# Transposing the FFN's quantised x by DMA in place of TensorE and ScalarE

## The diff under test

For half tiles 4 to 31 the 8 matmuls of TensorE and the two casts of ScalarE go, and SyncE issues one DMA transpose from xi_t to xqT_t for each. It waits for the quantised half tile (v_xq) and for the end of the FC block that last read xqT_t (t_fc). FC waits for both transposes of its tile; VectorE waits for the transpose of half tile n - 1 before it writes xi_t again. The inverse DFTs at the end of the program stay in their places, under a changed condition.

```diff
--- before.py
+++ after.py
@@ -182,6 +182,7 @@
     t_wtr = sem("t_wtr")
     s_wev = sem("s_wev")
     xa_ld = sem("xa_ld")
+    xt_tr = [sem("xt_tr0"), sem("xt_tr1")]
     v_xfree = sem("v_xfree")
     v_xq = sem("v_xq")
     t_xtr = sem("t_xtr")
@@ -446,6 +447,8 @@
         for i in range(NT):
             if i + 2 < NT:
                 load_x(e, 2 * i + 4)
+            if i >= 1 and i + 1 < NT:
+                tr_x(e, 2 * i + 3)
             if i >= 1:
                 n = 2 * i - 2
                 load_hm(e, n + 1)
@@ -456,12 +459,20 @@
                 load_x2(e, n + 3)
             if i + 2 < NT:
                 load_x(e, 2 * i + 5)
+                tr_x(e, 2 * i + 4)
         load_hm(e, NSUB - 1)
         store_out(e, NSUB - 2)
         store_out(e, NSUB - 1)
         e.wait_ge(out_st[0], 16 * NSUB // 2)
         e.wait_ge(out_st[1], 16 * NSUB // 2)
 
+
+    def tr_x(e, n):
+        e.wait_ge(v_xq, n + 1)
+        e.wait_ge(t_fc, 16 * (n // 2))
+        a = n % 2
+        e.dma_start(out=tok3(xqT_t.ap(), TT)[:, :, 128 * a:128 * a + 128],
+                    in_=xi_t.ap(), transpose=True).then_inc(xt_tr[a], 16)
 
     def load_hm(e, n):
         k, a = n // 2, n % 2
@@ -861,7 +872,7 @@
 
 
     def xtr_ps(n):
-        return psB.ap() if n < 4 else psA.ap()
+        return psB.ap()
 
     def pe_xtr(e, n):
         e.wait_ge(v_xq, n + 1)
@@ -876,7 +887,11 @@
         last.then_inc(t_xtr, 1)
 
     def pe_fc(e, i):
-        e.wait_ge(s_xev, 2 * i + 2)
+        if i < 2:
+            e.wait_ge(s_xev, 2 * i + 2)
+        else:
+            e.wait_ge(xt_tr[0], 16 * (i - 1))
+            e.wait_ge(xt_tr[1], 16 * (i - 1))
         if i == 0:
             e.wait_ge(s_lo, 4)
         for q in range(16):
@@ -943,15 +958,10 @@
                 break
             pe_proj_chunk(e, i, 0)
             pe_proj_chunk(e, i, 1)
-            if i + 2 < NT:
-                e.wait_ge(s_gelu, 16 * i + 32)
-                pe_xtr(e, 2 * i + 4)
-            else:
+            if i + 2 >= NT:
                 pe_irfft(e, 2 * i)
             pe_proj_chunk(e, i, 2)
-            if i + 2 < NT:
-                pe_xtr(e, 2 * i + 5)
-            else:
+            if i + 2 >= NT:
                 pe_irfft(e, 2 * i + 1)
             pe_proj_chunk(e, i, 3)
 
@@ -1041,8 +1051,10 @@
         e.tensor_reduce(am32.ap(), blk3(xa_t.ap()), axis=AX.X, op=AluOpType.max,
                         apply_absolute_value=True)
         dve_scales32(e)
-        if n >= 1:
+        if 1 <= n <= 4:
             e.wait_ge(t_xtr, n)
+        elif n > 4:
+            e.wait_ge(xt_tr[(n - 1) % 2], 16 * ((n - 1) // 2 - 1))
         xi = xi_t.ap().bitcast(I16)
         e.tensor_tensor(blk3(xi), blk3(xa_t.ap()), bc32(am32.ap()),
                         op=AluOpType.mult).then_inc(v_xfree, 1)
@@ -1520,8 +1532,6 @@
             if i + 2 < NT:
                 act_xn(e, 2 * i + 4)
                 act_xn(e, 2 * i + 5)
-                act_xev(e, 2 * i + 4)
-                act_xev(e, 2 * i + 5)
         for n in range(NSUB - 4, NSUB):
             act_th(e, n)
```

## The program it belongs to

```
x = hidden_states                       # (8, 4096, 1024) f32
xn = layernorm(x)
# spectral branch: rfft of 64-token chunks; low bins: block-causal attention,
# high bins: causal depthwise conv, gelu, pointwise, gate; then irfft
s = attn_ref(xn, ...)
# block_quant: per 32 elements of K, exponent of the largest, 3 bits of mantissa
h = block_quant(xn) @ block_quant(w_fc).T + b_fc       # 1024 -> 4096
y = block_quant(gelu(h)) @ block_quant(w_proj).T + b_proj   # 4096 -> 1024
out = x + s * silu(y)
```

## The kernel as it stood

| | |
|---|---|
| time, median of 3 runs | 1477.84 us (1474.41 to 1544.27) |
| profiled execution, span of its slowest core | 1471.7 us (cores 1453.4 to 1471.7) |
| busy: TensorE, VectorE, ScalarE | 1279.7, 1018.5, 691.0 us |
| 28 of the 32 half tiles' transposes (line 873, into psA), from 598.3 to 1351.5 us | 224 matmuls |
| stretch 860 to 920 us: TensorE, VectorE, ScalarE busy | 60.00, 43.15, 30.30 us |
| the same stretch: granted TensorE clock, DMA share | 1.00, 0.22 |

### Its profile

The page is one execution under the profiler, slowest core; times in us unless marked ns, Lnnn a source line. Parts: engine busy times, 40 slices in busy tenths (PEclk is TensorE's granted clock), DMA queues, the critical chain, the costliest instruction groups (busy, mean ns, idle before and its releaser), DMA issues.

```text
span 1471.7 us, 24798 instructions; the slowest of 8 cores (1453.4 to 1471.7 us)
## 1 busy us (share of the span) xinstructions
PE 1279.7 (87%) x8592; PEld 831.7 (57%) x8592; DVE 1018.5 (69%) x1418; ACT 691.0 (47%) x1308; POOL 52.6 (4%) x91
## 2 busy tenths in 40 slices
PE   2879888976354689999999999999999999999976
PEld 1445545543232367667577577576675675775732
DVE  7478768568588436776767767767767767767663
ACT  6545645423455266356355264363462553653600
POOL 3400101000000000000000000000000000000000
PEclk9989999999555798999999999999999999999988
DMA  8976754865675390121121121221211211211202
GB/s 201 219 202 183 193 174 168 170 198 168 213 271 203 101 307 2 34 96 44 58 87 55 62 86 38 79 73 37 94 58 48 90 51 58 87 51 51 72 32 76
DMA packets 49032, 165.21 MB, mean 112 GB/s; under 512 B 6413, under 2 KB 8526, under 8 KB 44814
## 3 DMA queue, kind: packets, MB, share of 16 engines
q1 hardware_dynamic: 37214, 136.11, 28.4%
q0 software_dynamic: 11696, 27.53, 8.9%
HBM read 132.94 MB, written 42.21 MB: 119 GB/s over the span
## 4 chain that ended last, share of the span: by engine, by line
PE 69%; DVE 10%; DMA 9%; DVEq 5%; issue 3%; ACT 2%; SPq 1%; POOL 0%; another core or an unknown queue 0%; ACTq 0%; POOLq 0%
PE psA L893 30%; PE psB L911 28%; DMA gow<-gwT 3%; DMA hg_s<-Hg 3%; PE psA L752 2%; PE psB L781 2%; DVE wq L1013 1%; DVEq L1194 1%; PE psB L928 1%; DMA xa_t<-x 1%; PE psA L610 1%; DMA wst<-wpjP 1%; DVE Hg L1264 1%; DVEq L1000 1%; DVEq L1237 1%
## 5 line engine op out<-in xcount | busy, mean ns | idle before, releaser
L893 PE MATMUL psA<-xqT_t,WfcT 128*128 128x256 bf16 x4096 | 460.4, 275 | 7.8 <-ACT xqT_t L1464 4.9
L893 PEld LDWEIGHTS psA<-xqT_t,WfcT 128*128 128x128 bf16 x4096 | 403.4, 99 | 66.8 <-issue 8.5
L911 PE MATMUL psB<-WpjT,hq_t 128*128 128x512 bf16 x1920 | 421.7, 379 | 0.0
L911 PEld LDWEIGHTS psB<-WpjT,hq_t 128*128 128x128 bf16 x1920 | 186.7, 98 | 216.7
L1474 ACT ACTIVATE h_t<-psA,bfc_t 128x256 f32<-128x256 f32 x512 | 215.0, 473 | 194.8 <-PE psA L893 188.7
L1061 DVE TENSOR_TENSOR acc_t<-acc_t,ab_t 128x512 bf16<-128x512 bf16 x224 | 95.3, 425 | 149.3 <-ACT ab_t L1485 140.8
L1083 DVE TENSOR_TENSOR hq_t<-h_t,rsb_t 128x2048 int16<-128x2048 f32 x64 | 146.5, 2289 | 63.0 <-PE psB L911 60.6
L1485 ACT ACTIVATE ab_t<-h_t 128x512 bf16<-128x512 f32 x256 | 160.3, 632 | 5.4 <-DVE acc_t L1061 5.4
L1490 ACT ACTIVATE xa_t<-xa_t,nmr_t,rstd_t 128x1024 f32<-128x1024 f32 x32 | 39.6, 1238 | 127.5 <-DMA xa_t<-x 127.5
L1464 ACT CAST xqT_t<-psA 128x512 bf16<-128x512 f32 x56 | 30.1, 589 | 122.6 <-PE psA L873 122.6
L1087 DVE TENSOR_TENSOR hq_t<-hq_t,scb_t 128x2048 bf16<-128x2048 int16 x64 | 78.4, 1225 | 6.2 <-issue 0.4
(11 more groups left out here) (148 smaller groups left out, 1338.5 us busy)
## 6 DMA issues: line engine op xcount, KB each, us to landing
xt<-x SPq DMA_DIRECT2D x32, 512.0 KB, 7.6
wst<-wfcP SPq DMA_DIRECT2D x16, 1024.0 KB, 10.0
wst<-wpjP SPq DMA_DIRECT2D x16, 1024.0 KB, 6.8
xa_t<-x SPq DMA_DIRECT2D x32, 512.0 KB, 3.5
x_t<-x SPq DMA_DIRECT2D x32, 512.0 KB, 3.5
out<-x_t SPq DMA_DIRECT2D x32, 512.0 KB, 2.6
wfc_s<-wq SPq DMA_DIRECT2D x16, 512.0 KB, 8.5
wpj_s<-wq SPq DMA_DIRECT2D x16, 512.0 KB, 6.0
```

What stands on the lines that cost most here:

```text
L893: last = e.matmul(psA.ap()[:, 512 * (q % 4) + TT * r: 512 * (q % 4) + TT * r + TT], WfcT.ap()[:, 1024 * t + 128 * s:1024 * t + 128 * s + 128],
L911: last = e.matmul(bankB(2 * a + nh), hq_t.ap()[:, TT * t + 128 * a:TT * t + 128 * a + 128], wp4[:, 8 * nh:8 * nh + 8, t, :], start=(t == 0 ...
```

## Expected

TensorE was taken to bound the FFN stage without a gap; removing 28 x 0.45 = 12.6 us from 1477.8 gave 1465.2 us. A little stall made it 1466 us, range 1459 to 1522.

## Timing with the edit

Run time went down by 1.0%.

The changed kernel takes 1461.7 us (median of 4 runs, 1460.47 to 1464.93). Its ratio to the kernel before is 0.9899, with a 95% interval of 0.9881 to 0.9916. On 1477.84 us this ratio is a gain of 14.9 us (12.4 to 17.6 by the interval), and so about 1%, within 2%. The profiled execution took 1464.93 us; the span of its slowest core is 1463.2 us (cores 1449.6 to 1463.2), where it was 1471.7 us.

The account below looks back on a forecast made before the run.

Parts of the forecast that it names:

- allowance: Whole kernel: a little stall in some tiles is likely, so 1466 us was taken instead of 1465.2 us.
- TensorE bounds the loop: FFN stage: TensorE runs without a gap; eight transpose matmuls hold 0.45 us per half tile, 28 x 0.45 = 12.6 us gain.
- ScalarE's casts are worth nothing: FFN loop: two casts per half tile go, but ScalarE was waiting there, so they gain nothing.
- A transpose by DMA takes 5 to 8 us behind a load of x: DMA queue: a 256 KB transpose behind a load of x takes 5 to 8 us, mostly hidden.
- some tiles stall a little: FFN loop: a little stall from DMA transposes is likely in some tiles, moving the estimate to 1466 us.
- 0.31 for slower: Whole kernel: chance 0.31 that the changed kernel is slower by over 2%.
- the bare sum: Whole kernel: the end moves by the gain alone, 1477.8 - 12.6 = 1465.2 us.
- The slack: FFN loop: first transpose has 7.7 us before VectorE waits, the second 9.0 us before TensorE does.
- The strongest way to the other side: FFN loop: transposes of 11 us lose 5.4 us in each of 14 tiles, about 1541 us; no chance of its own.
- the prediction's way of counting: FFN tile: first transpose's end, 2.6 us until the second half is ready, its transpose, compared with the free end at 956.3.

## Afterwards

### Why the prediction was right in its sum and wrong in its allowance

The main cause of the measured gain is that 224 transpose matmuls left the path of TensorE, which is busy without a gap in the FFN. The step from one FC block (the matmuls of the first FFN layer for one tile) to the next fell from 57.33 to 56.44 us on every core, 14 x 0.89 = 12.5 us in all. The proof is two opposite edits. With 8 idle matmuls put back for each half tile, and the DMA transposes kept, the step was 57.33 us again and the ratio to the kernel before 0.9995 (0.9964 to 1.0025). With 1 matmul in place of 8 in the kernel before, with no DMA transpose and all casts and waits kept (7 of 8 blocks are then not transposed), the step was 56.55 us and the ratio 0.9939 (0.9914 to 0.9963).

Point by point:

- **TensorE bounds the loop, and the matmuls are on its path at 0.45 us for each half tile; the gain is 12.6 us.** Right: 12.5 us by the steps. The whole time moved by 14.9 us (12.4 to 17.6). The other 2.4 us are inside the interval, no step of the loop shows them, and their cause stays open; what lies outside the loop varies by more than that. The slowest cores of the two profiled executions are only 8.5 us apart (1471.7 and 1463.2 us): the changed kernel reaches its third FC block 6.0 us later (619.39 for 613.40), gains 11.6 us in the 13 steps behind it, and has an end 2.9 us shorter (a load of Hm took 4.70 us there for 6.05, and the matmuls behind it 13.81 for 14.91). The eight cores reach the third FC block between 597.9 and 613.4 us in the kernel before, and between 604.5 and 616.0 us in the kernel with one matmul, whose code up to the transposes of the fifth half tile is the same.
- **ScalarE's casts are worth nothing.** Right: ScalarE's busy time fell by 30.4 us. With the matmuls put back none of it showed, and with the casts kept and the matmuls cut to one the gain was there.
- **A transpose by DMA takes 5 to 8 us behind a load of x; some tiles stall a little; 0.31 for slower.** This is the step that failed. The transposes took 3.4 us (2.7 to 4.9) from issue to landing, against 7.2 and 9.4 us that the loop leaves them, and no tile stalled: each step was 56.44 us. The forecast was moved from the bare sum of 1465.2 us to 1466 us, and its range up to 1522 us, for a stall that was not there; the bare sum stood closer to the measured 1461.7 us. The load of x took 3.5 us for twice the bytes, and the transpose was taken as slower than that without a row for it. Standing behind a load costs little: with each transpose done four times, one after the other, the first took 3.5 us in the median and those after it 2.8 us.
- **The slack: a first transpose has 7.7 us before VectorE writes its source buffer again, a second one 9.0 us before TensorE reads its result.** Nearly right: 7.2 and 9.4 us from the issue. With each transpose done twice the step stayed at 56.44 us, and VectorE waited 1.7 us in all.
- **The strongest way to the other side: transposes of 11 us, 5.4 us lost in each tile, 1541 us.** The mechanism is real and the chain went as described: with each transpose done four times (12.7 and 12.0 us in one tile) VectorE waited 5.4 us and TensorE 8.4 us, where the prediction's way of counting gives about 8 us. Its price leaves a term out. During that wait the granted clock fell to 0.50, and the first 80 matmuls then took 11.80 instead of 8.73 us. Over 14 tiles this slow start was 2.4 us in the mean, on top of a mean wait of 8.3 us, and the kernel took 1613.27 us (one run). No run has a wait of 5.4 us in the loop. But in the tile with the 8.4 us the clock was at 0.50 from 893 us on, 4.7 us after the wait began, so that a wait of 5.4 us would probably have had a slow start as well, and 1541 us was probably too low.

### What to carry to other kernels

Where one engine runs without a gap, count what each small piece holds in its chain (0.45 us for 8 matmuls), multiply, and believe the sum. Work moved to another queue cost nothing here, as its landing fitted between the last write and the next need on both sides, the source buffer's and the destination's; a test that does the moved work twice shows whether the slack is real. Take the time of an unknown transfer from the nearest row (3.5 us for twice the bytes), and widen the range on both sides of it. When a wait does reach TensorE, add the slow start behind it to its price (2.4 us for 80 matmuls behind waits of 8.3 us, in the mean).

### What the runs showed of the hardware

A DMA transpose of 128 x 1024 bf16 (256 KB) within SBUF landed 2.8 us after its issue in the median when the transpose ahead of it had landed, and 3.4 us when it stood behind a load of x. In the changed kernel its issue held the SyncE queue for 1.23 to 1.35 us, where a load of x of twice the bytes held it for 0.33 us. The rows of SyncE's queue (packets, MB, share of 16 engines' span) are here for the kernel before, for the changed one and for that with four transposes in place of one:

```profile
q1 hardware_dynamic: 37214, 136.11, 28.4%
```

```profile
q1 hardware_dynamic: 66782, 143.45, 31.3%
```

```profile
q1 hardware_dynamic: 155486, 165.48, 35.7%
```

28 transposes are 29568 packets more, 1056 each. In engine time they are 0.313 x 1463.2 - 0.284 x 1471.7 = 40.0 us, 1.4 us of all 16 engines for each transpose; from one to four it is 0.357 x 1611.6 - 0.313 x 1463.2 = 117.4 us for 84, again 1.4 us. That is 262144 bytes in 1.4 us, about 187 GB/s, where the rest of this queue's traffic moves 136.11 MB in 418 us, 326 GB/s. The Trainium skill, Advanced Engine Details and Errata, section X-Bar Transpose (TRN2), says that transpose DMAs are as fast as regular ones and expects 350 to 400 GB/s per core. These runs do not agree: here a transpose is a little over half as fast as the queue's other traffic. Its packets are short, 248 bytes in the mean against 3657 bytes of the kernel before, and no run separates the transposing from the short packets.

TensorE's granted clock was 1.00 from 620 to 1380 us in the changed kernel, on all eight cores. In the kernel with four transposes in place of one it was 1.00 up to 892 us and 0.50 (1.2 of 2.4 GHz) from 893 us on, while TensorE waited from 888.3 to 896.75 us, and 1.00 again from 903 us on. The Trainium skill, TensorE: Matmul & The Clock Gate, Part 1, has the same two states, half rate when idle and full rate when busy; the trace agrees.
